# The first attention of a two-tower model by token halves, four heads beside each other, and another rounding of weights

### What is the reference?

```python
# token features: embeddings, windowed table look-up, one product, layer norm -> x
# first attention, 16 heads of size 16, causal
q, k, v = (split_heads(lora_linear(x, w, a, b)) for each)   # x @ w.T + (x @ a.T @ b.T) / 16
scores = jnp.einsum('bhqd,bhkd->bhqk', q, k) / jnp.sqrt(jnp.float32(HEAD_DIM))
scores = jnp.where(causal, scores, -jnp.inf)
attn = jax.nn.softmax(scores, axis=-1)
ctx = jnp.einsum('bhqk,bhkd->bhqd', attn, v)
return lora_linear(ctx, wo, ao, bo)
# feed-forward with block-rounded weights and inputs, 256 -> 704 -> 256
scale = jnp.max(jnp.abs(xb), axis=-1, keepdims=True) / 6.0      # blocks of 16
xn = xb / scale
idx = jnp.searchsorted(_MID, jnp.abs(xn))
q = _GRID[idx] * jnp.sign(xn) * scale      # grid 0, .5, 1, 1.5, 2, 3, 4, 6
```

### Which lines change?

The first attention is written anew. Queries, keys and scores go by token halves; four heads lie in the four 32-row groups of the array, their scores in four PSUM banks. For the first half only the keys that can be seen are computed (they were left out before too). Values are formed transposed: the 32 columns of a head's values are the stationary side, so that four heads land in the four 32-row strips of one bank and need no turning. The sums come from the exponentials' accumulator, and their inverses are spread over rows by products with the identity. The value projection is no longer padded, two LoRA pieces move into the attention and the keep-warm products of the attention go; the norm ahead of it gets some. The weight rounding takes the larger of the scaled magnitude and one constant as the rounding addend: one magnitude on ScalarE and two steps on VectorE in place of four steps on VectorE. Its first two scale pieces move into the norms ahead and its last two chunks into the norm behind.

```diff
-def attention(nc, name, after, src, res, w_in, w_out, hd, ident, mask, scale, keys, bias_qk, bias_v, bias_out,
-              beside, warming=(0,) * NH):
...
+def first_attention(nc, name, after, src, res, w_qk, w_v, w_out, ident, mask, scale, lora, quantiser):
+    HEADS = HG
+    HALF = HEADS * P
+    ROUNDS = [(t, g, kt) for t in range(QT) for g in range(NG) for kt in range(t + 1)]
+    qk = ph.sb("qk", [P, NG, 2, S])
+    v_sb = ph.sb("v_sb", [P, QT, H, L0_PAD])
+    probs, probs_t = ph.sb("probs", [P, 2, NG * HALF]), ph.sb("probs_t", [P, 2, NG * HALF])
+    neg_max, sums, inv_sum = (ph.sb(n, [P, QT, H]) for n in ("neg_max", "sums", "inv_sum"))
+    out, out_t = ph.sb("out", [P, NG * P]), ph.sb("out_t", [P, QT, NG * P])
+
+    score_ps, pt_ps = ph.psum("score_ps", [P, HEADS, BANK]), ph.psum("pt_ps", [P, 2, BANK])
+    val_ps, acc_ps = ph.psum("val_ps", [P, BANK]), ph.psum("acc_ps", [P, BANK])
+
+    cleared, qk_full, qk_kept, v_full, v_kept = (ph.sem(n) for n in ("cleared", "qk_full", "qk_kept", "v_full", "v_kept"))
+    score_full, max_ready, exp_done = ph.sem("score_full"), ph.sem("max_ready"), ph.sem("exp_done")
+    pt_full, pt_kept, val_done, out_kept = (ph.sem(n) for n in ("pt_full", "pt_kept", "val_done", "out_kept"))
+    inverted, spread_full, divided, out_full, added = (ph.sem(n) for n in ("inverted", "spread_full", "divided", "out_full", "added"))
+    lora_full, lora_added = ph.sem("lora_full"), ph.sem("lora_added")
+
+    qk_homes = {(0, 0): score_ps[:, 0, :], (1, 0): score_ps[:, 1, :], (0, 1): val_ps[:, :], (1, 1): acc_ps[:, :]}
+    lora_homes = [pt_ps[:, 1, :], acc_ps[:, :]]
+    spread_homes, out_homes = [acc_ps[:, :], score_ps[:, 0, :]], [acc_ps[:, 0:S], score_ps[:, 1, 0:S]]
+
+    def rows(j):
+        return slice(j * L0_PAD, (j + 1) * L0_PAD)
+
+    def half(t):
+        return slice(t * P, (t + 1) * P)
+
+    def slot(t, g):
+        return (0, g * HALF) if t == 0 else (1 - g // 2, g % 2 * 2 * HALF)
+
+    def probs_of(t, g, j):
+        i, at = slot(t, g)
+        width = (t + 1) * P
+        return probs[:, i, at + j * width:at + (j + 1) * width]
+
+    def probs_t_of(t, g, kt):
+        i, at = slot(t, g)
+        return probs_t[:, i, at + kt * HALF:at + (kt + 1) * HALF]
+
+    def score_of(t, g, j):
+        width = (t + 1) * P
+        at = g * width % BANK
+        return score_ps[:, j, at:at + width]
 
     @ph.tensor
     def _(pe):
+
+        def project(part, t):
+            for i in range(2):
+                g = 2 * part + i
+                for which in range(2):
+                    for k in range(KD):
+                        w = w_qk[:, k, which * L0_INNER + g * P:which * L0_INNER + (g + 1) * P]
+                        mm = pe.matmul(qk_homes[part, t][:, (2 * i + which) * P:(2 * i + which + 1) * P], w, tokens(src, k)[:, half(t)],
+                                       start=(k == 0), stop=(k == KD - 1))
+            mm.then_inc(qk_full, 1)
+
+        def project_v():
+            for t in range(QT):
+                for k in range(KD):
+                    mm = pe.matmul(pt_ps[:, 0, t * D:(t + 1) * D], tokens(src, k)[:, half(t)], w_v[:, k, :], start=(k == 0), stop=(k == KD - 1))
+            mm.then_inc(v_full, 1)
+
+        def lora_product(i):
+            if i == 1:
+                pe.wait_ge(qk_kept, 4)
+            for at, a, b in lora.parts[lora.in_pieces + i]:
+                mm = pe.matmul(lora_homes[i][:, at:at + b.shape[1]], a, b, start=True, stop=True)
+            mm.then_inc(lora_full, 1)
+
+        def scores(t, part):
+            pe.wait_ge(qk_kept, 2 if t == 0 else 3 + part)
+            if t == 1:
+                pe.wait_ge(max_ready, 16 if part == 0 else 24)
+            for g in (range(NG) if t == 0 else (2 * part, 2 * part + 1)):
+                for j in range(HEADS):
+                    mm = pe.matmul(score_of(t, g, j), qk[rows(j), g, 0, half(t)], qk[rows(j), g, 1, 0:(t + 1) * P], start=True, stop=True)
+            mm.then_inc(score_full, 1)
+
+        def turn_probs(r):
+            t, g, kt = ROUNDS[r]
+            pe.wait_ge(exp_done, H * t + HEADS * (g + 1))
+            if r == 0:
+                pe.wait_ge(v_kept, 1)
+            elif r == 1:
+                pe.wait_ge(lora_added, 1)
+            else:
+                pe.wait_ge(pt_kept, r - 1)
+            for j in range(HEADS):
+                mm = pe.transpose(pt_ps[:, r % 2, j * P:(j + 1) * P], probs_of(t, g, j)[:, kt * P:(kt + 1) * P], ident[:, :])
+            mm.then_inc(pt_full, 1)
+
+        def values(t, part):
+            pe.wait_ge(pt_kept, (4, 8 + 4 * part)[t])
+            if (t, part) == (0, 0):
+                pe.wait_ge(v_kept, 1)
+                pe.wait_ge(qk_kept, 3)
+            if (t, part) == (1, 0):
+                pe.wait_ge(out_kept, 1)
+            for g in (range(NG) if t == 0 else (2 * part, 2 * part + 1)):
+                for kt in range(t + 1):
+                    for j in range(HEADS):
+                        mm = pe.matmul(val_ps[rows(j), g * P:(g + 1) * P], v_sb[:, kt, HEADS * g + j, :], probs_t_of(t, g, kt)[:, j * P:(j + 1) * P],
+                                       start=(kt == 0), stop=(kt == t))
+            mm.then_inc(val_done, 1)
+
+        def spread_sums(t):
+            pe.wait_ge(inverted, t + 1)
+            if t == 0:
+                pe.wait_ge(lora_added, 2)
+            else:
+                pe.wait_ge(max_ready, 2 * H)
+            for g in range(NG):
+                for j in range(HEADS):
+                    inverse = inv_sum[:, t, HEADS * g + j:HEADS * g + j + 1].broadcast_to([P, L0_PAD])
+                    mm = pe.matmul(spread_homes[t][rows(j), g * P:(g + 1) * P], inverse, ident[:, :], start=True, stop=True)
+            mm.then_inc(spread_full, 1)
+
+        def project_out(t):
+            pe.wait_ge(divided, t + 1)
+            pe.wait_ge(lora_added, 2)
+            for g in range(NG):
+                for m in range(KD):
+                    mm = pe.matmul(out_homes[t][:, m * P:(m + 1) * P], w_out[:, g, m * P:(m + 1) * P], out_t[:, t, g * P:(g + 1) * P],
+                                   start=(g == 0 and m == 0), stop=(g == NG - 1), skip_group_check=True)
+            mm.then_inc(out_full, 1)
+
         begin(pe, after)
+        project(0, 0); project(1, 0); scores(0, 0); lora_product(0); project(0, 1); project_v(); scores(1, 0); turn_probs(0)
+        project(1, 1); turn_probs(1); turn_probs(2); turn_probs(3); turn_probs(4); scores(1, 1); turn_probs(5); turn_probs(6)
+        values(0, 0); lora_product(1); turn_probs(7); turn_probs(8); spread_sums(0); turn_probs(9); values(1, 0); turn_probs(10)
+        turn_probs(11); spread_sums(1); values(1, 1); project_out(0); project_out(1)
 
     @ph.scalar
     def _(act):
+
+        def keep_qk(part, t):
+            act.wait_ge(qk_full, 2 * t + part + 1)
+            act.activation(qk[:, 2 * part:2 * part + 2, :, half(t)], qk_homes[part, t].rearrange("p (g w n) -> p g w n", g=2, w=2), ACT.Copy).then_inc(qk_kept, 1)
+
+        def keep_v():
+            act.wait_ge(v_full, 1)
+            act.wait_ge(cleared, 1)
+            act.activation(v_sb[:, :, :, 0:L0_HD], pt_ps[:, 0, :].rearrange("p (t h d) -> p t h d", t=QT, h=H), ACT.Copy).then_inc(v_kept, 1)
+
+        def exps(t, g):
+            for j in range(HEADS):
+                h = HEADS * g + j
+                act.wait_ge(max_ready, H * t + h + 1)
+                act.activation(probs_of(t, g, j), probs_of(t, g, j), ACT.Exp, bias=neg_max[:, t, h:h + 1], scale=-1.0,
+                               accum_out=sums[:, t, h:h + 1]).then_inc(exp_done, 1)
+
+        def keep_probs_t(r):
+            t, g, kt = ROUNDS[r]
+            act.wait_ge(pt_full, r + 1)
+            if t == 1 and g == 2 and kt == 0:
+                act.wait_ge(val_done, 1)
+            act.activation(probs_t_of(t, g, kt), pt_ps[:, r % 2, :], ACT.Copy).then_inc(pt_kept, 1)
+
+        def keep_out(t):
+            act.wait_ge(val_done, 2 * t + 1)
+            if t == 1:
+                act.wait_ge(divided, 1)
+            act.activation(out[:, :], val_ps[:, :], ACT.Copy).then_inc(out_kept, 1)
+
+        def magnitude(c):
+            quantiser.magnitude(act, 1)
+
         begin(act, after)
+        magnitude(0); keep_qk(0, 0); magnitude(1); keep_qk(1, 0); magnitude(2); exps(0, 0); exps(0, 1); keep_qk(0, 1); exps(0, 2)
+        keep_v(); exps(0, 3); keep_probs_t(0); exps(1, 0); keep_probs_t(1); keep_probs_t(2); keep_qk(1, 1); keep_probs_t(3)
+        exps(1, 1); keep_probs_t(4); exps(1, 2); keep_probs_t(5); keep_probs_t(6); keep_out(0); keep_probs_t(7); exps(1, 3)
+        keep_probs_t(8); keep_probs_t(9); magnitude(3); keep_probs_t(10); keep_probs_t(11); magnitude(4); keep_out(1)
+        magnitude(5); magnitude(6); magnitude(7)
 
     @ph.vector
     def _(dve):
+
+        def maxima(t, g):
+            dve.wait_ge(score_full, 1 if t == 0 else 2 + g // 2)
+            if t == 1 and g == 2:
+                dve.wait_ge(pt_full, 4)
```

(198 more changed lines are left out.)

147 lines of the change are left out of this document (25 added, 122 removed).

### What does the profiler show before the change?

The page is one execution under the profiler, slowest core; times in us unless marked ns, Lnnn a source line. Parts: engine busy times, 40 slices in busy tenths (PEclk is TensorE's granted clock), DMA queues, the critical chain, the costliest instruction groups (busy, mean ns, idle before and its releaser), DMA issues.

```text
span 628.8 us, 11915 instructions; the slowest of 8 cores (618.3 to 628.8 us)
## 1 busy us (share of the span) xinstructions
PE 593.5 (94%) x4312; PEld 442.6 (70%) x4312; DVE 382.3 (61%) x1271; ACT 317.7 (51%) x941; POOL 171.7 (27%) x206
## 2 busy tenths in 40 slices
PE   5899999898889978999999999999999999999997
PEld 2457777666655655459966986698669856985797
DVE  3227686144436562796389548954894589458843
ACT  1213343132125553288448845883587358736872
POOL 1004222000010000571057115711561256135500
PEclk9557696688989998999999999999999999999999
DMA  7970000000033000405331534062407240704000
GB/s 170 331 214 1 2 0 2 0 1 0 1 131 136 2 1 1 150 20 165 130 134 28 191 105 143 18 222 74 144 18 227 69 142 18 259 28 144 18 19 17
DMA packets 17577, 54.65 MB, mean 87 GB/s; under 512 B 11191, under 2 KB 12991, under 8 KB 14959
## 3 DMA queue, kind: packets, MB, share of 16 engines
q1 hardware_dynamic: 17519, 53.89, 26.7%
HBM read 50.48 MB, written 0.26 MB: 81 GB/s over the span
## 4 chain that ended last, share of the span: by engine, by line
PE 88%; DVE 5%; ACT 2%; issue 1%; POOL 1%; DMA 1%; SPq 1%; DVEq 0%; POOLq 0%; ACTq 0%
PE lay_proj_ps L894 5%; PE lay_proj_ps L906 5%; PE lay_turn_ps L1021 4%; PE lay_val_ps L967 4%; PE lay_score_ps L933 4%; PE lay_turn_ps L917 4%; PE lay_pt_ps L947 4%; PE lay_proj_ps L980 4%; PE lay_acc_ps L980 4%; PE lay_acc_ps L894 3%; PE lay_score_ps L894 3%; PE lay_proj_ps L1021 3%; PE lay_acc_ps L1029 3%; PE lay_proj_ps L1029 3%; PE attn_probs_t_ps L118 2%; PE start_lora_ps L1487 2%
## 5 line engine op out<-in xcount | busy, mean ns | idle before, releaser
L1284 POOL TENSOR_TENSOR lay_rnorm<-lay_rnorm,expo 128x8 f32<-128x8 f32 x48 | 86.0, 1791 | 4.0
L1087 ACT ACTIVATE lay_probs<-lay_probs,lay_neg_max 128x128 f32<-128x128 f32 x192 | 74.4, 395 | 1.7 <-DVE lay_neg_max L1159 1.7
L1159 DVE CUSTOM_DVE_ANT_0 lay_probs<-lay_score_ps,local_mask,lay_rnorm 128x128 f32<-128x128 f32 x192 | 54.8, 346 | 5.4 <-PE lay_score_ps L933 5.4
L230 POOL TENSOR_TENSOR tower_norm_rstd<-tower_norm_var,expo 128x2 f32<-128x2 f32 x5 | 3.5, 700 | 168.3 <-DVE tower_norm_var L225 116.7
L1288 POOL TENSOR_TENSOR lay_qk<-lay_qk,lay_rnorm 128x256 f32<-128x256 f32 x48 | 32.6, 679 | 54.5 <-DVE lay_qk L1205 53.3
L1183 DVE TENSOR_REDUCE lay_ssq<-lay_sq 128x8 f32<-128x512 f32 x48 | 32.6, 680 | 17.7 <-ACT lay_sq L1070 17.7
L1087 ACT ACTIVATION_READ_ACCUMULATOR lay_probs<-lay_probs,lay_neg_max 128x1 f32 x192 | 37.3, 194 | 0.0
L1298 POOL TENSOR_TENSOR lay_rstd<-lay_var,expo 128x1 f32<-128x1 f32 x12 | 6.6, 550 | 103.4 <-DVE lay_var L1220 103.4
L1167 DVE TENSOR_TENSOR lay_probs<-lay_probs,lay_inv_sum 128x512 f32<-128x512 f32 x48 | 33.8, 704 | 1.6
L917 PEld LDWEIGHTS lay_turn_ps<-ident,lay_qk 128*128 128x128 f32 x192 | 22.6, 141 | 16.9 <-issue 13.5
L894 PE MATMUL lay_proj_ps<-att,xr 128*128 128x512 f32 x72 | 33.9, 593 | 0.0
(11 more groups left out here) (267 smaller groups left out, 1422.1 us busy)
## 6 DMA issues: line engine op xcount, KB each, us to landing
att<-in_w SPq DMA_DIRECT2D x5, 3072.0 KB, 13.1
w_ff<-in_w_ff SPq DMA_DIRECT2D x6, 2176.0 KB, 8.8
att<-in_w SPq DMA_DIRECT2D x5, 1024.0 KB, 5.8
tower_l<-in_l_w SPq DMA_DIRECT2D x1, 4096.0 KB, 28.9
att<-in_w SPq DMA_DIRECT2D x1, 4096.0 KB, 15.2
lay_v_shift<-lay_v_sb SPq DMA_DIRECT2D x24, 128.0 KB, 2.3
tower_raw<-in_w_quant SPq DMA_DIRECT2D x1, 2240.0 KB, 17.4
tower_spare<-in_l_w SPq DMA_DIRECT2D x1, 2048.0 KB, 9.7
```

The source lines that it names most:

```text
L1087: act.activation(probs[:, b % SLOTS, u, j, :], probs[:, b % SLOTS, u, j, :], ACT.Exp, bias=neg_max[:, b % SLOTS, u, j:j + 1], scale=-1.0, ...
L1159: dve.tensor_tensor_reduce(probs[:, b % SLOTS, u, j, :], score_ps[:, j, u * P:(u + 1) * P], mask[:, t, :], rnorm[:, g, t, head:head + 1], ...
L1284: pool.tensor_tensor(rnorm[:, g, t, :], rnorm[:, g, t, :], expo[:, :], ALU.pow).then_inc(rnorm_ready.sem, 1)
```

### What were the times without the change?

| | us |
|---|---|
| two runs | 631.39, 657.05; median 644.22 |
| profiled execution | 630.53 |
| span of its slowest core (core 2) | 628.8 |
| first norm of this part ("norm0") starts | 28.4 |
| first attention | 42.0 to 120.7 |
| norm and quantised feed-forward | 120.7 to 173.0 |
| norm and second attention | 173.0 to 246 |
| norm and six layers | 246 to the end |

### What was predicted before the run?

The prediction took TensorE to bound the old first attention and ScalarE the new one, at about 48 to 50 us instead of 78.7. With minus 2 ahead and plus 2 behind, 630.5 - 29 = 602 us, range 592 to 618.

### Faster or slower?

The kernel now needs 7.1% less time.

The slowest core now takes 587 to 588 us where it took 630 to 636 us before: the ratio is 0.9291 (95% interval 0.9269 to 0.9312), 45 us less. The forecast was 602 us with a range from 592 to 618. The direction was right; the gain is half again as large as forecast (29 us in the sum).

The account below looks back on a forecast made before the run.

Parts of the forecast that it names:

- 29 us in the sum: First attention: the stage takes about 48 to 50 us instead of 78.7, minus 29 us.
- TensorE's stream bounds the attention before, and shrinks: First attention: TensorE work counts at either clock; about 48 us at the full clock before, an estimated 26 after.
- The narrow tiles run beside each other at about a quarter of their price in turn: First attention's scores and values: 32 records in 64x64 tiles take 1.03 us, against 4.5 in turn; the same expected here.
- VectorE drops two of four rounding steps, about 12 us, and no longer bounds: Weight rounding: two of four steps go in each of eight chunks, 0.74 us a step; VectorE no longer bounds.
- ScalarE takes over with 34 us of work between 8 us of start and 6 us of end, 48 to 50 us in all: First attention: ScalarE limits, with exponentials and reads 20.5 us, evictions 7, copies and magnitudes 6; stage 48 to 50 us.
- Less work ahead, minus 2; a colder TensorE behind, plus 2: Fewer LoRA pieces ahead, minus 2 us; two rounding chunks in the following norm and colder TensorE in the feed-forward, plus 2.
- the wait for the weights' transfer: First norm, ahead of the attention: weight scales may wait there for the weights' transfer; no size given.
- The way to end slower, tiles that do not overlap and a stream so sparse that the clock stays at half: First attention: 46 us of full-clock work takes 90 us, kernel 642 us; chance of slower by over 2% 0.02.
- the half clock at the end of the old attention: Old first attention, after VectorE ends the waits from 82 to 98 us: TensorE runs 22.7 us at granted clock 0.55.

### Why was the prediction right in direction and too small?

The main cause of the gain is the new layout of the first attention, by token halves with four heads side by side. With the two parts of the change that could be put into the kernel before, the shorter rounding and the loss of the keep-warm products, the attention still took 61 to 71 us (median 65.6, against 74.5 in the kernel as it was) at a granted clock of 0.67 to 0.83; with the new layout it takes 37.7 us at 1.00. So some 28 of the 37 us that the stage gained came with the layout.

It acts twice over. TensorE has less to do: the length of the attention times its granted clock is 47 to 51 us on the eight cores of that variant, an estimate, about 48 us, of what the old order would need at the full clock, against 37.7. By that estimate this is 10 of the 28 us. And TensorE does it at the full clock, the other 18. All four kernels with the new layout had 0.87 to 1.00 in the attention, the four with the old one 0.67 to 0.94; why, no run shows.

Part of TensorE's saving is not overlap of the tiles. In the chain of waits of the kernel before, the values (L425) and the scores (L399) of one of the sixteen heads take, where the clock is full (core 2; start, us, what):

```profile
73.34 0.33 PE attn_probs_t_ps L410 x3
73.67 0.59 PE attn_val_ps L425 x6
74.26 0.85 PE attn_score_ps L399 x4
```

That makes an estimated 23 us for all scores and values (16 x 0.85 + 16 x 0.59). After the change TensorE is busy with them for 6.7 us (3.5 and 3.2), and for 12.5 us when the heads come one behind the other (5.1 and 7.4). Why so much is gained even then is not shown.

Three more moves came with the layout and were not tested by themselves. Two of the four weight-scale pieces went ahead of the attention and two chunks of the rounding behind it: in the variant with both parts TensorE idled for only 2.6 to 4.8 us of the attention, so waits for VectorE can't have cost more than that directly; what their going does to the clock is open. Two LoRA pieces came into the attention, which adds work. And the norm ahead got keep-warm products: cores 1 and 3 of the kernel before entered the attention at a granted clock of 1.00, had 0.95 in its first 13 us, and still took 74.4 us, as much as cores 0 and 4 (74.5 and 74.4), which came in at 0.50; so it was not the clock at the start that held the old attention up.

Point by point:

- *TensorE's stream bounds the attention before, and shrinks.* Right. It was busy for 70 of 74.5 us; the estimate of 26 us at the full clock for what is left came out at 30.4, that of 48 for the stream before at about 53 (70.25 x 0.76); only without the keep-warm products it is some 48.
- *The narrow tiles run beside each other at about a quarter of their price in turn.* The price side by side was right: a block of 32 value records takes 1.01 us. The price in turn was not: the block takes 2.39 us then, where the forecast had 4.5 for 32 records of 128 columns, so the tiles save a factor of 2.4 and not 4. With the order of the heads turned so that TensorE had 7.5 us more, the kernel lost 4.4 us.
- *VectorE drops two of four rounding steps, about 12 us, and no longer bounds.* Too large, and the conclusion wrong. The shorter rounding alone took VectorE in the old attention from 47.2 to 38.0 us, 9 us less; the fall to 31.2 us in the new one holds the moved pieces too. And in the new chain of waits VectorE ends the waits before the first exponential and from 63 us on. With the rounding left out, the attention went from 37.7 to 34.3 us; with the four old steps back it went to 43.1 and the kernel lost 6.6 us.
- *ScalarE takes over with 34 us of work between 8 us of start and 6 us of end, 48 to 50 us in all.* This is the step that failed, and with it the forecast: the term was about 13 us too large. The 20.5 us for the exponentials were the sum of mean durations, activation plus accumulator read. Those overlap: four activations with their reads take 1.54 us (128 columns) and 1.97 us (256) in the chain of waits, 14.0 us for all 32 (4 x 1.54 + 4 x 1.97). The evictions follow each other at 0.48 us, so twelve are 5.8 and not 7 us, and not all of ScalarE's work lies on the path. With the rounding left out, on a core with 34.4 us, the start took 6.1 us, ScalarE's stretch from the first exponential to the last eviction 20.6, and the end 7.5. On the path of those 20.6 us are 12.3 us of exponentials, six evictions (2.9), three copies (1.4) and some 4 us that mostly pass on TensorE's values and turned probabilities. With the rounding in place ScalarE ends the waits for 14 us of the attention only, and the rounding adds the 3.4 us that make it 37.7. The stage ended 12 us under its forecast (37.7 against 49.7) and the kernel 14 (588 against 602).
- *Less work ahead, minus 2; a colder TensorE behind, plus 2.* Ahead it was 1.6 to 3.5 us, though the wait for the weights' transfer that the prediction named did come (on core 0 the chain runs through that transfer until 24.9 us). The plus 2 behind did not come: norm and feed-forward took 52.1 to 52.6 us on five cores and 49.7 to 51.3 on three, against 52.4 to 52.5 on seven and 49.6 on one before. At a granted clock of 1.00 they take 49.7 to 49.8 us with the two chunks of rounding and 49.4 with the rounding left out, so the chunks cost at most 0.4 us.
- *The way to end slower, tiles that do not overlap and a stream so sparse that the clock stays at half.* Neither came. Even with the tiles in turn the attention took 42.2 us at a clock of 1.00 (up to 44.1 at 0.95 on other cores), and it runs at 1.00 with TensorE idle for 7.3 of 37.7 us.

The prediction took the half clock at the end of the old attention as a fact beside the stretch that VectorE bounds. The runs tie it to that stretch: in the kernel before, the shorter rounding alone brought the clock of core 0 behind it from 0.53 to 1.00 and the kernel 14 us, though VectorE had only 9 us less to do (47.2 to 38.0 us busy in the attention). The forecast was not built on that clock, so this did not spoil its sum. The clock may also be why the two parts gave 11 us (keep-warm products out) and 14 us (shorter rounding) alone and no more than 14 together; that is not shown.

In the Trainium skill, the page "TensorE: Matmul & The Clock Gate" gives under "Measured speedup vs the span model" 2.38 times for three column tiles at 512 columns. The 2.4 times for four column tiles here (2.39 us in turn against 1.01 side by side, 128 columns each) is of that order.

### What carries over to other kernels?

Durations of neighbouring records of one engine can overlap (here 2.33 us of exponentials and reads took 1.54); the price of a series is read from its starts, or from a piece of the chain of waits with its count, not from mean times count. A stage that keeps TensorE waiting can be charged twice, once for the wait and once for a half clock behind it (here 9 us less on VectorE gave 14 us), so look at the granted clock behind each stretch that another engine bounds before pricing what its relief is worth. And test parts in pairs: keep-warm products that cost the attention 7 us in one version earned their time in the next (61.9 us with them, 65.6 without).

### What did the runs show of the hardware?

- TensorE can stay at 1.2 GHz with no gap in its work: in the kernel before with the shorter rounding and no keep-warm products, core 0 was busy for 27.98 of 28 us at a granted clock of 0.50, after a stretch in which it idled for 3.7 of 27.3 us. With one keep-warm product of 256 columns per head more, the clock of core 0 there was 0.95 and then 1.00; yet cores 2, 4 and 7 of that same kernel had 0.50 from 58 to 70 us with TensorE busy for 12.00 of 12 us, so such products do not hold the clock up by themselves. With the new attention it was 1.00 at 30.4 busy of 37.7 us.
- A VectorE step with two SBUF inputs can wait for GpSimd. On core 4 after the change, GpSimd's unscaling starts at 65.57 us and takes 1.14; VectorE's step that starts at 65.59 takes 1.72 us, and the same step with GpSimd idle 0.73.

```profile
65.57 1.14 POOL L1486 TENSOR_TENSOR tower_raw<-att 128x560 f32<-128x560 f32 x1 [6.76 <-DVE att L1509]
```

```profile
63.98 0.73 DVE L1508 SCALAR_TENSOR_TENSOR att<-att 128x560 f32<-128x560 f32 x1
...
65.59 1.72 DVE L1508 SCALAR_TENSOR_TENSOR att<-att 128x560 f32<-128x560 f32 x1
```

  The Trainium skill says on the page "SBUF — State Buffer", under "Who interferes with whom", that a VectorE instruction with two SBUF inputs contends with a GpSimd instruction that reads SBUF, and that the later one blocks. The trace agrees: about 1 us of the 1.14 is added, and GpSimd loses nothing in it. As each chunk's unscaling is released by the chunk's last step, it meets the next chunk's first step: the three that follow each other there took 1.72, 1.14 and 1.71 us. The lengthened steps stand in the chain of waits (1.73 us at 64.89 on core 0), and so does the step of 2.53 us at 42.58, beside a scaling of a piece on GpSimd that took 2.52 us from 41.98 on; they are a part of why VectorE ends the waits after the change.
